# One row tile's last 8 blocks come in two small loads of their own, of 124 rows and of 4

## The chip, the cores and the metric

The kernel runs on one core of a Trainium2 chip. The metric is the time of one execution on the device, in microseconds; less is better. Before the change it is 111.08 us, the median of three runs (111.03 to 111.18).

## What is computed

Two matrices of features (`wfts` and `bfts`, each 1024 x 5120, float32) go through the same narrow layer of four outputs. The results are mixed by a column `stm` and run through two tiny layers:

```python
w = jnp.einsum('bf,of->bo', wfts, ft_w) + ft_b
b = jnp.einsum('bf,of->bo', bfts, ft_w) + ft_b
acc = stm * jnp.concatenate([w, b], axis=1) + (1.0 - stm) * jnp.concatenate([b, w], axis=1)
l1_x = jnp.clip(acc, 0.0, 1.0)
l2_x = jnp.clip(jnp.einsum('bi,oi->bo', l1_x, l1_w) + l1_b, 0.0, 1.0)
return jnp.einsum('bi,oi->bo', l2_x, l2_w) + l2_b
```

Nearly all bytes are the two matrices, 21 MB each, which are read once. The result is a column of 1024 numbers.

## The kernel before

The rows stand in 8 tiles of 128 (`TILES`), one row per partition; the 5120 features are 160 blocks (`BLOCKS`) of 32 columns (`Q`), so one block is 128 bytes of a row. On chip there are two buffers, `raw[0]` and `raw[1]`, which together hold one whole matrix: for the first side (`wfts`) `rows` views each of them as four whole tiles, tiles 0 to 3 in `raw[0]` and 4 to 7 in `raw[1]`. The second side (`bfts`) goes into the same buffers again, the first half of the features of all tiles into `raw[0]`, then the second half into `raw[1]`.

SyncE (SP) issues all the large loads, in this order: tile 0 of the first side in two halves (L205), tiles 1 to 7 in one load each of 128 rows x 20480 bytes (L207). Then it waits for `unit_done` 1, which says that TensorE has used up tiles 0 to 3, and issues 8 loads of the second side's first half (L210). After `unit_done` 2, with tiles 4 to 7 used up, it issues the 27 loads of `PIECES` (L213), which get smaller toward the end. At the end it stores the second half of the result (L217). ScalarE (ACT) issues four loads of parameters of 8 rows each (L252) and the store of the first half (L282). A load raises its semaphore by 16 once all of it has landed.

VectorE (DVE) transposes each tile in place, in 32 x 32 blocks. For the first side it makes two transposes of 128 x 2560 per tile (L313); ahead of a tile's first half it waits for `row_loaded` of that tile, for tile 0 for each half. For the second side it makes one per load (L304), each behind the wait for its load. TensorE multiplies the transposed blocks with the weights, laid out on a diagonal in `w_diag`, and adds up in PSUM. For the first side it takes four tiles at a time (L367): it starts when seven of their eight half-tiles are turned (`rows_turned`), goes on when the eighth is, and then raises `unit_done`. For the second side it follows in steps (L377), with the small layers of the first 512 rows between the last steps. The layers of the other 512 rows come behind the last product: mixing (L327), three short products (L403, L410, L417) and three short VectorE operations between them (L331, L333, L335).

Each engine does its work in the order in which the program has it; the semaphores are all waits between engines.

Of the kernel before, what the change touches and what calls it, by code (L numbers as in the profile page):

```python
# [10 lines left out]
P = 128  # L11
Q = 32
# [6 lines left out]
BLOCKS = FEATURES // Q  # L19
# [7 lines left out]


HALF_T = TILES // 2
HALVES = ((0, 40), (40, 40))  # L30
RANGES = ((0, 30), (30, 20), (50, 15), (65, 10), (75, 5))
PIECES = ([(0, 80, 0)] + [(first, blocks, t) for t in range(1, HALF_T) for first, blocks in HALVES]
          + [(first, blocks, t) for first, blocks in RANGES for t in range(HALF_T, TILES)])
FIRST_PIECES = 2 * HALF_T - 1


SPREAD = ((0, 20), (20, 20), (40, 20), (60, 10), (70, 10))
STEPS = (*((FIRST_PIECES - 1 + i, first, blocks, 0, HALF_T) for i, (first, blocks) in enumerate(SPREAD)),
         *((FIRST_PIECES + (i + 1) * HALF_T, first, blocks, HALF_T, HALF_T)
           for i, (first, blocks) in enumerate(RANGES)))  # L40
# [10 lines left out]

GROUPS = HALF_T
GN = Q
# [33 lines left out]
def evaluate(nc, wfts, bfts, small_in, out):  # L87
    feats = [x.rearrange("(t p) f -> p t f", p=P) for x in (wfts, bfts)]

    with ExitStack() as ctx:  # L90
# [6 lines left out]
        def sem(name):  # L97
            return ctx.enter_context(nc.semaphore(name))
# [37 lines left out]

        first_loaded = [sem(f"first_loaded{half}") for half in range(2)]
        row_loaded = [sem(f"row_loaded{t}") for t in range(1, TILES)]
        loaded = [sem(f"loaded{t}") for t in range(TILES)]
        tail_loaded = [sem(f"tail_loaded{k}") for k in range(len(PIECES))]  # L140
        small_in_place = sem("small_in_place")
# [46 lines left out]
        rows = [x[:].rearrange("p (t h) f -> p t (h f)", h=2) for x in raw]  # L188
        eye = small[:, S_EYE:S_EYE + Q]

        def repeat(part, times):
            k, m = part.shape
            return part.rearrange("k (a m) -> k a m", a=1).broadcast_to([k, times, m])
# [7 lines left out]
        @block.sync  # L201
        def _(sp):
            for half in range(2):
                part = slice(half * HALF_F, (half + 1) * HALF_F)
                sp.dma_start(rows[0][:, 0, part], feats[0][:, 0, part]).then_inc(first_loaded[half], 16)  # L205
            for t in range(1, TILES):
                sp.dma_start(rows[t // HALF_T][:, t % HALF_T], feats[0][:, t]).then_inc(row_loaded[t - 1], 16)  # L207
            sp.wait_ge(unit_done, 1)
            for t in range(TILES):
                sp.dma_start(raw[0][:, t], feats[1][:, t, 0:HALF_F]).then_inc(loaded[t], 16)  # L210
            sp.wait_ge(unit_done, 2)
            for i, (first, blocks, tile) in enumerate(PIECES):
                sp.dma_start(raw[1][:, tile, first * Q:(first + blocks) * Q],  # L213
                             feats[1][:, tile, HALF_F + first * Q:HALF_F + (first + blocks) * Q]
                             ).then_inc(tail_loaded[i], 16)
            sp.wait_ge(y_ready, 1)
            sp.dma_start(halves[1], y_out[1][:]).then_inc(stored, 16)  # L217
            sp.wait_ge(first_stored, 16)
            sp.wait_ge(stored, 16)
# [64 lines left out]
        @block.vector  # L284
        def _(dve):
            dve.wait_ge(small_in_place, SMALL_IN)
            nc.vector.tensor_copy(to_all[:], repeat(eye, NQ)).then_inc(to_all_set, 1)  # L287
            nc.vector.transpose(w_cols[:].rearrange("p b o c -> p (b o c)"),  # L288
                                small[:, S_W:S_W + W_BLOCKS * Q]).then_inc(w_turned, 1)
            dve.wait_ge(cols_spread, 1)  # L290
            nc.vector.tensor_copy(cols[:], p_cols[:, 0:C_END]).then_inc(cols_ready, 1)
            dve.wait_ge(cols_ready, 1)
            mask = cols[:, C_MASK:C_MASK + PAIRS]
            whole = [P, PAIRS, HID]
            dve.wait_ge(l1_turned, 1)
            nc.vector.tensor_tensor(l1_diag[:], mask.rearrange("p (g a) -> p g a", a=1).broadcast_to(whole),  # L296
                                    p_l1w[:, 0:HID].rearrange("p (a h) -> p a h", a=1).broadcast_to(whole),
                                    ALU.mult).then_inc(l1_ready, 1)
            nc.vector.tensor_scalar(l2_diag[:], mask, cols[:, C_L2W:C_L2W + 1], None,
                                    ALU.mult).then_inc(l2_ready, 1)  # L300

            def turn(side, first, blocks, tile):
                part = raw[side][:, tile, first * Q:(first + blocks) * Q]
                return nc.vector.transpose(part, part)  # L304

            for t in range(TILES):
                for half in range(2):
                    if t == 0:
                        dve.wait_ge(first_loaded[half], 16)
                    elif half == 0:  # L310
                        dve.wait_ge(row_loaded[t - 1], 16)
                    part = rows[t // HALF_T][:, t % HALF_T, half * HALF_F:(half + 1) * HALF_F]
                    nc.vector.transpose(part, part).then_inc(rows_turned, 1)  # L313
            for t in range(TILES):
                dve.wait_ge(loaded[t], 16)
                if t < TILES - 1:
                    turn(0, 0, HALF_B, t).then_inc(tiles_turned, 1)
                else:
                    turn(0, 0, HALF_B // 2, t).then_inc(tiles_turned, 1)
                    turn(0, HALF_B // 2, HALF_B // 2, t).then_inc(tiles_turned, 1)  # L320
            for i, piece in enumerate(PIECES):
                dve.wait_ge(tail_loaded[i], 16)
                turn(1, *piece).then_inc(tail_turned, 1)

            dve.wait_ge(b_summed, 1)
            dve.wait_ge(mix_ready, 2)
            nc.vector.tensor_tensor(mixed[1][:, N // 2:N], acc[1][:, N // 2:N], mix[1][:, N // 2:N],  # L327
                                    ALU.mult).then_inc(b_mixed, 1)

            dve.wait_ge(x1_sum, 1)  # L330
            nc.vector.tensor_scalar(x1[1][:], p_x1[1][:, 0:GN], 0.0, 1.0, ALU.max, ALU.min).then_inc(x1_ready, 1)  # L331
            dve.wait_ge(x2_sum, 1)
            nc.vector.tensor_scalar(x2[1][:], p_x2[1][:, 0:GN], 0.0, 1.0, ALU.max, ALU.min).then_inc(x2_ready, 1)  # L333
            dve.wait_ge(y_sum, 1)
            nc.vector.tensor_scalar(y_out[1][:], p_y[1][0:PAIRS, 0:GN], cols[0:PAIRS, C_L2B:C_L2B + 1], None,  # L335
                                    ALU.add).then_inc(y_ready, 1)
# [128 lines left out]
```

## Time and profile before

| | |
|---|---|
| median of three runs | 111.08 us (111.03 to 111.18) |
| the profiled execution's own time | 111.53 us |
| its span in the trace | 109.7 us |
| VectorE busy | 91.7 us (84%) |
| TensorE products busy | 52.9 us (48%) |
| TensorE weight loads busy | 44.6 us (41%) |
| ScalarE, GpSimd busy | 14.8, 8.1 us |
| moved by DMA | 42.20 MB, mean 385 GB/s |
| mean granted clock of TensorE | 0.876 |

The span runs from the first to the last instruction of the profiled execution, and all times in the trace count from its start. Busy time alone doesn't tell what sets the end; for that one reads which wait ends last. The views used below are: the page with its totals; the chain that ended last, followed back from the last instruction; an engine's instructions in order of time, with the idle time before them and what ended it; the issues of a line with the time from issue to landing; and the DMA packets of a stretch. In that last view "under 512 B" counts the packets smaller than 512 bytes. A data packet of the large loads is never that small, since a row of one load has at least 640 bytes.

### The profile page before, as it was taken

What the parts mean: (1) busy time and instruction counts of PE and PEld (TensorE: products, weight loads), DVE (VectorE), ACT (ScalarE), POOL (GpSimd) and SP (SyncE); (2) the same over time, 40 slices, a digit from 0 to 9 for tenths busy, and PEclk for the clock granted to TensorE, in tenths of its full rate; (3) what the DMA queues carried; (4) which work ended last, traced back from release to release, by engine and by line L of the source; (5) the groups of instructions that cost most, each with busy time, mean ns of one, the idle gap of its engine ahead of it and who ended that gap; (6) DMA issues with size and microseconds to landing.
All of it is one profiled execution on the core that took longest, in us unless ns stands there. A gap on an engine that the chain in (4) does not pass through costs nothing.

```text
span 109.7 us, 2657 instructions
## 1 busy us (share of the span) xinstructions
PE 52.9 (48%) x1236; PEld 44.6 (41%) x1236; DVE 91.7 (84%) x61; ACT 14.8 (13%) x20; POOL 8.1 (7%) x14
## 2 busy tenths in 40 slices
PE   0003920000039959000029995723989706998771
PEld 0004810000039958000029994702556305988550
DVE  0003599999999957989899999999999999999941
ACT  0404999900000000000000000010000000001000
POOL 8903000000000000000000000020000000001120
PEclk9999999999999999995555599679599985589999
DMA  3999999999999999999999999999999999999500
GB/s 71 388 432 466 418 426 455 418 440 448 388 455 426 431 440 396 446 418 411 422 422 418 417 429 420 426 417 429 412 412 411 412 406 405 397 396 387 166 4 1
DMA packets 6474, 42.20 MB, mean 385 GB/s; under 512 B 800, under 2 KB 2336, under 8 KB 4160
## 3 DMA queue, kind: packets, MB, share of 16 engines
q1 hardware_dynamic: 6368, 41.95, 92.4%
q8 instruction: 9, 0.15, 0.5%
q10 hardware_dynamic: 96, 0.10, 0.3%
q14 instruction: 1, 0.01, 0.0%
HBM read 42.04 MB, written 0.00 MB: 383 GB/s over the span
## 4 chain that ended last, share of the span: by engine, by line
DMA 53%; PE 25%; DVE 12%; SPq 4%; issue 3%; ACT 0%
DMA raw<-wfts 44%; PE acc L367 12%; PE acc L377 11%; DVE raw L304 9%; DMA raw<-bfts 9%; SPq L207 3%; DVE raw L313 3%; SPq L205 1%; PE p_x L403 0%; PE p_l1w L359 0%; PE p_x L410 0%; DVE mixed L327 0%; ACT b_sums L274 0%; PE p_y L417 0%; DVE y_out L335 0%
## 5 line engine op out<-in xcount | busy, mean ns | idle before, releaser
L313 DVE STREAM_TRANSPOSE raw<-raw 128x2560 f32<-128x2560 f32 x16 | 44.1, 2812 | 2.9 <-DMA raw<-wfts 2.9
L304 DVE STREAM_TRANSPOSE raw<-raw 128x2560 f32<-128x2560 f32 (+6 forms) x36 | 45.2, 1326 | 0.2 <-DMA raw<-bfts 0.2
L367 PE MATMUL acc<-raw,w_diag 128*32 128x128 f32 x640 | 23.9, 322 | 33.8 <-DVE raw L313 30.7
L367 PEld LDWEIGHTS acc<-raw,w_diag 128*32 128x32 f32 x640 | 22.4, 132 | 35.0 <-issue 21.2
L377 PE MATMUL acc<-raw,w_diag 128*32 128x128 f32 (+3 forms) x528 | 23.3, 339 | 10.0 <-DVE raw L304 8.9
L377 PEld LDWEIGHTS acc<-raw,w_diag 128*32 128x32 f32 x528 | 17.2, 127 | 15.8 <-DVE raw L304 10.5
L263 ACT COPY w_diag<-w_cols 32x640 f32<-32x640 f32 x8 | 10.4, 1349 | 0.2 <-DVE w_cols L288 0.2
L287 DVE COPY to_all<-small 32x128 f32<-32x128 f32 x1 | 0.2, 215 | 9.5 <-DMA small<-params 9.5
L272 ACT COPY w_sums<-acc 128x256 f32<-128x256 f32 x1 | 0.4, 372 | 49.9 <-PE acc L367 49.9
L342 PE MATMUL p_cols<-small,to_all 32*128 32x38 f32 x2 | 0.6, 402 | 9.9 <-DVE to_all L287 9.9
L236 POOL TENSOR_TENSOR mixed<-w_sums,mix 128x256 f32<-128x256 f32 x1 | 0.7, 724 | 62.0 <-ACT w_sums L272 62.0
L342 PEld LDWEIGHTS p_cols<-small,to_all 32*128 32x128 f32 x2 | 0.5, 308 | 9.8 <-DMA small<-params 9.8
L226 POOL MEMSET w_diag<- 128x5120 f32 x1 | 4.4, 4354 | 0.0
L274 ACT COPY b_sums<-acc 128x128 f32<-128x128 f32 x1 | 0.3, 266 | 26.3 <-PE acc L377 26.3
L238 POOL TENSOR_TENSOR mixed<-b_sums,mix 128x128 f32<-128x128 f32 x1 | 0.5, 455 | 25.8 <-ACT b_sums L274 25.8
L355 PE MATMUL acc<-part_row,ftb_all 1*128 1x256 f32 x4 | 2.0, 664 | 0.0
L254 ACT ACT_TABLE_LOAD x1 | 1.3, 1283 | 4.0 <-issue 4.0
L355 PEld LDWEIGHTS acc<-part_row,ftb_all 1*128 1x128 f32 x4 | 1.2, 330 | 0.2
L296 DVE TENSOR_TENSOR l_diag<-cols,p_l1w 128x128 f32<-128x128 f32 x1 | 0.3, 288 | 1.1 <-PE p_l1w L351 1.1
L348 PE MATMUL p_stm<-stm_by_tile,to_quarters 32*128 32x256 f32 x2 | 1.2, 699 | 0.0
L327 DVE TENSOR_TENSOR mixed<-acc,mix 128x128 f32<-128x128 f32 x1 | 0.3, 292 | 1.0 <-PE acc L377 1.0
L268 ACT ACTIVATE mix<-p_stm,cols 128x256 f32<-128x256 f32 x2 | 1.0, 560 | 0.0
(45 smaller groups left out, 14.4 us busy)
## 6 DMA issues: line engine op xcount, KB each, us to landing
raw<-wfts SPq DMA_DIRECT2D x7, 2560.0 KB, 30.7
raw<-bfts SPq DMA_DIRECT2D x9, 1280.0 KB, 21.1
raw<-bfts SPq DMA_DIRECT2D x6, 640.0 KB, 13.2
raw<-wfts SPq DMA_DIRECT2D x2, 1280.0 KB, 7.3
raw<-bfts SPq DMA_DIRECT2D x4, 480.0 KB, 16.7
raw<-bfts SPq DMA_DIRECT2D x4, 320.0 KB, 15.0
raw<-bfts SPq DMA_DIRECT2D x4, 240.0 KB, 12.2
raw<-bfts SPq DMA_DIRECT2D x4, 160.0 KB, 9.2
```

The costliest lines, as they stand in the source:

```text
L205: sp.dma_start(rows[0][:, 0, part], feats[0][:, 0, part]).then_inc(first_loaded[half], 16)
L207: sp.dma_start(rows[t // HALF_T][:, t % HALF_T], feats[0][:, t]).then_inc(row_loaded[t - 1], 16)
L226: nc.gpsimd.memset(w_diag[:], 0.0).then_inc(diag_zeroed, 1)
L254: nc.scalar.copy(to_pairs[:], stretch(eye[0:PAIRS, 0:PAIRS], HID)).then_inc(to_pairs_set, 1)
L263: nc.scalar.copy(diag[:, :, :, s], w_cols[:].rearrange("p b o c -> p c b o")).then_inc(w_ready, 1)
L304: return nc.vector.transpose(part, part)
L313: nc.vector.transpose(part, part).then_inc(rows_turned, 1)
L342: nc.tensor.matmul(p_cols[:, 0:C_MASK], to_all[:].rearrange("k a m -> k (a m)"), small[:, S_EYE:S_EYE + C_MASK], start=True, stop=True)
L348: nc.tensor.matmul(p_stm[:, 0:N], to_quarters[:].rearrange("k j q i -> k (j q i)"), stm_by_tile[:], start=True, stop=True).then_inc(stm_sp ...
L355: nc.tensor.matmul(acc[side][:, 0:N], ftb_all[:].rearrange("k a m -> k (a m)"), part_row[:], start=True, stop=False)
L367: done = nc.tensor.matmul(acc[0][j * Q:(j + 1) * Q, group * HALF_T * Q:(group + 1) * HALF_T * Q], w_diag[:, b].rearrange("p q s o -> p (q ...
L377: done = nc.tensor.matmul(acc[1][j * Q:(j + 1) * Q, tile * Q:(tile + tiles) * Q], w_diag[:, half * HALF_B + b].rearrange("p q s o -> p (q ...
```

## The change

Tile 2 of the first side is loaded without its last 8 blocks: its load now has 128 rows of 152 blocks (19456 bytes). The 8 blocks, 1024 bytes of each row, follow directly in two loads of their own, one for rows 0 to 123 and one for rows 124 to 127. Both raise a new semaphore `few_loaded` by 16. VectorE waits for 32 of it ahead of the second half of tile 2. All other loads, the data in the buffers and all products are as before.

```diff
--- before.py
+++ after.py
@@ -27,6 +27,11 @@
 
 
 HALF_T = TILES // 2
+
+
+FEW_TILE, FEW_BLOCKS, FEW_ROWS = 2, 8, 124
+FEW_FIRST = BLOCKS - FEW_BLOCKS
+
 HALVES = ((0, 40), (40, 40))
 RANGES = ((0, 30), (30, 20), (50, 15), (65, 10), (75, 5))
 PIECES = ([(0, 80, 0)] + [(first, blocks, t) for t in range(1, HALF_T) for first, blocks in HALVES]
@@ -136,6 +141,7 @@
 
         first_loaded = [sem(f"first_loaded{half}") for half in range(2)]
         row_loaded = [sem(f"row_loaded{t}") for t in range(1, TILES)]
+        few_loaded = sem("few_loaded")
         loaded = [sem(f"loaded{t}") for t in range(TILES)]
         tail_loaded = [sem(f"tail_loaded{k}") for k in range(len(PIECES))]
         small_in_place = sem("small_in_place")
@@ -204,7 +210,12 @@
                 part = slice(half * HALF_F, (half + 1) * HALF_F)
                 sp.dma_start(rows[0][:, 0, part], feats[0][:, 0, part]).then_inc(first_loaded[half], 16)
             for t in range(1, TILES):
-                sp.dma_start(rows[t // HALF_T][:, t % HALF_T], feats[0][:, t]).then_inc(row_loaded[t - 1], 16)
+                end = FEW_FIRST * Q if t == FEW_TILE else BLOCKS * Q
+                sp.dma_start(rows[t // HALF_T][:, t % HALF_T, 0:end], feats[0][:, t, 0:end]).then_inc(row_loaded[t - 1], 16)
+                if t == FEW_TILE:
+                    few = slice(end, BLOCKS * Q)
+                    for part in (slice(0, FEW_ROWS), slice(FEW_ROWS, P)):
+                        sp.dma_start(rows[0][part, t, few], feats[0][part, t, few]).then_inc(few_loaded, 16)
             sp.wait_ge(unit_done, 1)
             for t in range(TILES):
                 sp.dma_start(raw[0][:, t], feats[1][:, t, 0:HALF_F]).then_inc(loaded[t], 16)
@@ -309,6 +320,8 @@
                         dve.wait_ge(first_loaded[half], 16)
                     elif half == 0:
                         dve.wait_ge(row_loaded[t - 1], 16)
+                    elif t == FEW_TILE:
+                        dve.wait_ge(few_loaded, 32)
                     part = rows[t // HALF_T][:, t % HALF_T, half * HALF_F:(half + 1) * HALF_F]
                     nc.vector.transpose(part, part).then_inc(rows_turned, 1)
             for t in range(TILES):
```

## Rows read from the trace of the kernel before

**Rows 1.** the page: its first line and busy time of the engines
```profile
span 109.7 us, 2657 instructions
...
PE 52.9 (48%) x1236; PEld 44.6 (41%) x1236; DVE 91.7 (84%) x61; ACT 14.8 (13%) x20; POOL 8.1 (7%) x14
```

**Rows 2.** the chain that ended last: start us, us, what
```profile
5.33 48.65 DMA raw<-wfts
...
72.03 9.70 DMA raw<-bfts
```

**Rows 3.** VectorE in time: start, us, line, operation, [idle before, releaser]
```profile
12.61 27.38 DVE L313 STREAM_TRANSPOSE raw<-raw 128x2560 f32<-128x2560 f32 x10
41.81 5.57 DVE L313 STREAM_TRANSPOSE raw<-raw 128x2560 f32<-128x2560 f32 x2 [1.82 <-DMA raw<-wfts]
...
54.01 5.57 DVE L313 STREAM_TRANSPOSE raw<-raw 128x2560 f32<-128x2560 f32 x2 [0.53 <-DMA raw<-wfts]
...
81.74 23.19 DVE L304 STREAM_TRANSPOSE raw<-raw 128x2560 f32<-128x2560 f32 x27 [0.18 <-DMA raw<-bfts]
```

**Rows 4.** the issue of 47.9 by its line, then VectorE in time
```profile
DMA to landing us min/median/max: 30.7/30.7/30.7
...
78.66 2.90 DVE L304 STREAM_TRANSPOSE raw<-raw 128x1280 f32<-128x1280 f32 x2
```

**Rows 5.** the last load's issue by its line, then the last transpose
```profile
L213 SPq DMA_DIRECT2D raw<-bfts x1: 508/508/508, 97.7 to 97.7; - x1
...
DMA to landing us min/median/max: 6.7/6.7/6.7
...
104.63 0.30 DVE L304 STREAM_TRANSPOSE raw<-raw 128x160 f32<-128x160 f32 x1
```

**Rows 6.** the page: DMA queues, packets, MB, share of 16 engines
```profile
q1 hardware_dynamic: 6368, 41.95, 92.4%
q8 instruction: 9, 0.15, 0.5%
q10 hardware_dynamic: 96, 0.10, 0.3%
```

**Rows 7.** DMA packets of the stretches 32.85-33.75, 39.00-39.75 and 41.30-41.50
```profile
DMA packets 34, 0.37 MB, mean 410 GB/s; under 512 B 16, under 2 KB 16, under 8 KB 16
...
DMA packets 31, 0.33 MB, mean 437 GB/s; under 512 B 15, under 2 KB 15, under 8 KB 15
...
DMA packets 4, 0.06 MB, mean 307 GB/s; under 512 B 1, under 2 KB 1, under 8 KB 1
```

**Rows 8.** DMA queues between 38 and 40 us: the instruction queue
```profile
q8 instruction: 1, 0.02, 3.5%
```

**Rows 9.** DMA packets of the stretches 75.8-76.6, 76.6-77.7 and 77.9-78.25
```profile
DMA packets 43, 0.33 MB, mean 410 GB/s; under 512 B 11, under 2 KB 11, under 8 KB 11
...
DMA packets 47, 0.48 MB, mean 438 GB/s; under 512 B 0, under 2 KB 0, under 8 KB 0
...
DMA packets 19, 0.15 MB, mean 439 GB/s; under 512 B 4, under 2 KB 4, under 8 KB 4
```

**Rows 10.** stretches: engines' busy us; last are clock, DMA share and GB/s
```profile
12.60:41.80 29.20, 10.44 (x259) 9.86 (x261) 27.39 (x11) 9.43 (x9) 0.00 (x0) 1.00 1.00 430
...
54.00:72.00 18.00, 13.09 (x320) 12.04 (x320) 17.99 (x7) 0.00 (x0) 0.00 (x0) 0.69 1.01 422
...
98.00:101.00 3.00, 2.60 (x112) 2.33 (x100) 3.00 (x5) 0.27 (x1) 0.46 (x1) 1.00 1.06 397
```

**Rows 11.** tile 3's issue (chain), issues in time, landings of tile 3-4 issues
```profile
2.92 0.50 SPq L207
...
1.64 4.18 SPq L207 DMA_DIRECT2D raw<-wfts  x7
43.90 4.47 SPq L210 DMA_DIRECT2D raw<-bfts  x8
...
DMA to landing us min/median/max: 25.1/27.9/30.7
```

## The prediction

> **What bounds the kernel now.** Read the page first: the span is 109.7 us, VectorE (DVE) is busy 91.7 us of it, and TensorE, though second, 52.9 us [rows 1]. The chain of work that ended last then says which limit holds where. Up to 53.98 it is one long stretch of loading the first side, and after a transpose and a burst of products it is once more a load, the 9.70 us from an issue at 72.03 to its landing at 81.73 [rows 2]. A chain names one path only, so the third view is VectorE's own order in time. Its ten first transposes run without a break from 12.61, behind data that has long landed. Then it waits for a load three times, ahead of tiles 5, 6 and 7 of the first side, 1.82 us and twice 0.53 us (the row of tile 7 stands for both). From 54.01 it runs to 104.93 with one wait of 0.18 us at 81.74 [rows 3]. So the end is set by the landing of the first side's tile 7, and by every later landing that comes behind VectorE's pace.
>
> Those later landings come hardly ahead of it. The last load of the second side's first half was issued at 47.9 and took 30.7 us, so it landed at 78.6, and its transpose begins at 78.66 [rows 4]. The transpose of the next load waited for it [rows 3]. The last load of all, issued at 97.7, took 6.7 us and landed at 104.4, and the last transpose starts at 104.63 [rows 5]. VectorE and the loads run neck and neck for the last 50 us, and delaying any landing there by more than these margins (under 0.1, 0 and 0.2 to 0.3 us) delays the end.
>
> What is a landing made of? The 44 loads of the two sides have 128 rows each. The queue q1 carried 6368 packets: 44 x 128 rows and 44 x 16 small ones are 6336, and the store of 16 rows with its 16 small ones makes 6368. The queue q10 carried 96: the four parameter loads of 8 rows, then the other store, 4 x (8 + 8) + 16 + 16 [rows 6]. So each row is one packet, a load ends with one small packet for each DMA engine that takes part, and 128 rows use 16 engines, 8 rows only 8. A load has landed when the latest of its engines is through. The count of small packets shows how far these are apart. For tile 4 of the first side all 16 come within 0.9 us. For tile 5, 15 come between 39.00 and 39.75, and the last one only behind 41.3 [rows 7]. In that stretch lies one packet of the instruction queue, of 16 KB and some 1.1 us (3.5% of 16 engines over 2 us) [rows 8]: an engine that fetches instructions falls behind with its data. Nine such packets lie in the span [rows 6], five of them before 76 us, near 39, 46, 61, 67 and 74 (the first stands for them). And indeed of the last half-tile of the second side 11 small packets come between 75.8 and 76.6, none for the next 1.1 us, and then the other five, four of them between 77.9 and 78.25 [rows 9]. Each of the five fetches thus hit another engine, and the last five engines set every landing by more than 1 us over the other eleven.
>
> **What the change removes, adds and moves.** (1) Removed: 8 blocks, 1 KB of each of the 128 rows of tile 2's load. In the stage of large rows the engines moved 430 and 422 GB/s together [rows 10], 26.4 to 26.9 GB/s each. An engine loses 8 of its rows' 1 KB, 8192 B, which is 0.31 us.
>
> (2) Added: a load of 124 rows of 1 KB and one of 4. No row shows how 124 rows are shared out. The rows of this case show 128 rows on 16 engines, 16 on 16 and 8 on 8 [rows 6], always equal shares. Equal shares of 124 on at most 16 engines are 4 engines with 31 rows. Unequal ones are 16 engines with up to 8 rows. I take the four, because no load here has unequal shares. The four rows then are one for each of four engines. Such an engine reads 32 rows of 1 KB, 32768 B: 1.24 us at 26.4 GB/s. With rows of 1.3 to 1.9 KB the rate was 397 GB/s against 422 with 10 KB rows, 6% less [rows 10]; I take 8% for 1 KB, so 1.34 us. Less the 0.31 us of (1) the four engines fall back by 1.03 us, and the other twelve come forward by 0.31 us. The bounds: 0 for all, if 124 rows go over 16 engines, and +1.1 us if the small rows cost 12%.
>
> The Trainium skill has a rule for this, in DMA: Bandwidth & Descriptors, section "Why a DMA increments its semaphore by 16 and not by 1": a load issued by the sync or scalar queue is split over the largest number of engines up to 16 that divides its row counts, and those are the lowest-numbered ones. By that rule 124 rows go on 4 engines and the other four rows on the same 4, and the sum would be the one above; by the page's remark that another kind of queue splits such a load unevenly over 16 engines it would be close to nothing. The packets of the 8-row loads agree with the rule; on 124 rows no run here has shown anything.
>
> (3) SyncE issues two more loads ahead of tile 3's. Seven issues from 1.64 on took 4.18 us, 0.6 us each [rows 11], so the loads of tiles 3 to 7 are issued 1.2 us later, tile 3's at 4.1. The engines reach it when tile 2 has landed, at 21.9 (below), so this costs nothing. If that cover were gone it would cost the 1.2 us. The next issue waits for products until 43.90 [rows 11].
>
> (4) VectorE waits for the small loads before the second half of tile 2, its sixth transpose, which it reaches at 12.61 + 5 x 2.74 = 26.3 (ten take 27.38 us [rows 3]). Tile 3 was issued at 2.92 and lands 25.1 us later [rows 11], at 28.0; a tile of 2.62 MB takes 6.1 us at 430 GB/s [rows 10], so tile 2 lands at 21.9, and with 1.4 us more the small loads at 23.3, 3 us ahead. The wait itself is one more semaphore between two transposes that already run back to back with such waits in between; nothing. Tile 3 at 28.0 is used at 29.0 (six transposes), tile 4 at 34.1 is used at 34.5 (eight). With the four engines late, by 1.03 us less what they were ahead of the latest, tile 4 can hold VectorE by up to 0.7 us. That disappears in its wait of 1.82 us at 41.81 [rows 3]. TensorE's first group needs tiles 0 to 3 alone and isn't touched.
>
> (5) Tiles 5 to 7. The engine that sets them is 1.6 us behind the latest of the main group [rows 7]. If it isn't among the four it lands 0.31 us earlier, the four, 1.34 us closer to it, stay under its cover, and VectorE starts tile 7 at 53.70 instead of 54.01. If the engine of the second fetch (46 us) is among the four, tile 7 is late already; the end then comes out as in (6).
>
> (6) From 66 us on the picture turns. Every one of the five late engines lies within 0.5 us of the latest, four within 0.35 [rows 9]. One of them among the four gets 1.03 us on top, and lands the last half-tile 1.03 less 0 to 0.4 us later than now: with the four that are within 0.35, 0.7 to 1.0 us later; I take 0.85. VectorE has no slack there [rows 4], so it starts that transpose 0.85 us later, and the following load, which it waits for now [rows 3], too. From there on it runs through at its own pace, with margins as now, since both have moved alike. The 0.31 us gained at tile 7 is lost in the waiting.
>
> The sum: 111.53 us, the profiled execution's own time (its span of 109.7 us and 1.8 us around it), + 0.85 = 112.38. That execution is 0.45 us over the median of the three, so against the median 111.08 + 0.85 = 111.93 us.
>
> **The rivals.** Faster: four engines, but none of the five late ones is among them. Then all five are relieved of 8 KB. The latest of the eleven others is 1.6 us ahead of the latest of the five [rows 9], and of this 1.34 us go at most, so the late ones still set the landings, tile 7 and all landings come 0.31 us earlier, and VectorE, whose one remaining wait is for such a landing, ends 0.3 us earlier: 110.8 us. It decides at the last half-tile: a late engine among the four or not. If engines are hit without regard to their place, the chance that five different ones of 16 all miss a given four is (12 x 11 x 10 x 9 x 8)/(16 x 15 x 14 x 13 x 12) = 0.18. For it speaks nothing else; the profile's views don't number the engines.
>
> No change: 124 rows go over 16 engines unevenly, up to eight each. Each engine then reads what it read, 8 packets more, and the one with the fewest rows 4 KB (0.15 us) less, the four rows going elsewhere. That gives 110.95 to 111.15 us. Against it speak the equal shares of [rows 6].
>
> Worse than forecast: the latest engine itself is among the four, or an engine of the four is hit again by one of the four fetches after 76 us, when the last loads are only 0.3 us ahead [rows 5]: +1.0 to +1.3, 112.1 to 112.4 us.
>
> **How the numbers follow.** Four engines: 0.87, sixteen: 0.13. Of the first 0.82 has a late engine among the four: 0.71 for slower (0.55 near the forecast, 0.16 worse than it), and 0.16 for faster by 0.3 us. About 0.2%, 0.22 us, is what can be told from no change here, so the uneven split counts as the same, 0.13. Predicted is the likeliest case, 111.93 us; its own range is 111.6 to 112.4. The range of 8 in 10 has to reach to the unchanged case: 111.0 to 112.4 us.
>
> **What would show it.** q1 has 6368 + 128 + 8 = 6504 packets with four engines, 6368 + 140 + 8 = 6516 with sixteen for the 124 rows. The small packets of tile 3's load come in two groups over 1 us apart. Tile 7's transpose starts at 53.7. VectorE's own order in time then has new waits for loads of the second side between 66 and 82 us, 1.4 us in all (0.85, the 0.31 won before, and the 0.2 us that stand there now), and the last transpose starts near 105.5 in place of 104.63. The forecast is wrong if VectorE runs from 53.7 without such a wait (the faster case), or if q1's packets show 16 engines.

## The result, and the profile after

The changed kernel takes 111.53 us (median of six runs, 111.45 to 111.91), the one before 111.06 us (six runs, 110.96 to 111.18). The ratio is 1.0047, with a 95% interval of 1.003 to 1.0064: it is slower by 0.47 us. The profiled execution took 111.48 us with a span of 109.7 us. That of before had 111.53 us and the same span, 0.47 us over its own median of 111.06, so the two spans can't be set against each other as they are; the steps inside them can. The small products behind the last transpose are one place where the profiled execution of before was long: there 0.97 us passed between the last transpose's end and the product that the next VectorE instruction waits for, after the change 0.72 us.

VectorE's instructions in order of time, the view of [rows 3], of the changed kernel (its transposes have new line numbers, L326 for the first side and L315 for the second):

```profile
12.50 16.47 DVE L326 STREAM_TRANSPOSE raw<-raw 128x2560 f32<-128x2560 f32 x6
29.84 5.57 DVE L326 STREAM_TRANSPOSE raw<-raw 128x2560 f32<-128x2560 f32 x2 [0.86 <-DMA raw<-wfts]
35.93 5.57 DVE L326 STREAM_TRANSPOSE raw<-raw 128x2560 f32<-128x2560 f32 x2 [0.52 <-DMA raw<-wfts]
42.04 5.57 DVE L326 STREAM_TRANSPOSE raw<-raw 128x2560 f32<-128x2560 f32 x2 [0.54 <-DMA raw<-wfts]
48.14 5.57 DVE L326 STREAM_TRANSPOSE raw<-raw 128x2560 f32<-128x2560 f32 x2 [0.53 <-DMA raw<-wfts]
54.25 5.57 DVE L326 STREAM_TRANSPOSE raw<-raw 128x2560 f32<-128x2560 f32 x2 [0.54 <-DMA raw<-wfts]
59.74 22.08 DVE L315 STREAM_TRANSPOSE raw<-raw 128x2560 f32<-128x2560 f32 x9
82.03 23.12 DVE L315 STREAM_TRANSPOSE raw<-raw 128x2560 f32<-128x2560 f32 x27 [0.21 <-DMA raw<-bfts]
```

Before, the first wait came ahead of tile 5. Now VectorE waits for tile 3 already, at 29.84. From there the landings come in even steps of 6.10 us up to tile 7 at 54.25, in place of 54.01. Even steps mean that no instruction packet shows in them any more, as it did in the 1.82 us of [rows 3]: other engines, later than the one that it delayed, set all five landings. The wait at 81.74 is now at 82.03, and of the same length, 0.21 us instead of 0.18. So 0.24 us are lost by tile 7, 0.29 us by 82 us, and nothing more is lost on the way to the end. This accounts for 0.3 of the 0.47 us between the medians; the rest isn't to be seen in one execution of each.

The packets of the queue of the large loads, as in [rows 6]:

```profile
q1 hardware_dynamic: 6504, 41.95, 93.1%
```

6504 is what four engines for the 124 rows and four for the 4 rows make. The small packets of tile 3's load, counted in the stretches 26.9 to 27.9, 27.9 to 28.9 and 28.9 to 29.4 (before, all 16 came between 26.5 and 27.8):

```profile
DMA packets 34, 0.45 MB, mean 451 GB/s; under 512 B 12, under 2 KB 12, under 8 KB 12
...
DMA packets 18, 0.37 MB, mean 369 GB/s; under 512 B 0, under 2 KB 0, under 8 KB 0
...
DMA packets 18, 0.29 MB, mean 573 GB/s; under 512 B 4, under 2 KB 4, under 8 KB 4
```

Twelve engines are together and four more than 1 us behind. The same count for the last load of the second side's first half, in 75.9 to 77, 77 to 78 and 78 to 78.5, which answers to [rows 9]:

```profile
DMA packets 53, 0.47 MB, mean 428 GB/s; under 512 B 7, under 2 KB 7, under 8 KB 7
...
DMA packets 40, 0.40 MB, mean 399 GB/s; under 512 B 1, under 2 KB 1, under 8 KB 1
...
DMA packets 30, 0.23 MB, mean 451 GB/s; under 512 B 8, under 2 KB 8, under 8 KB 8
```

Seven are early and nine late by more than 1 us, where it was eleven and five. Nine is four and five: the instruction packets have fallen on five engines outside the four, and no engine carries both delays. What the engines moved while they read the small rows (the columns as in [rows 10]; GB/s is the last), before the change and after it:

```profile
20.00:23.00 3.00, 0.00 (x0) 0.00 (x0) 3.00 (x2) 2.10 (x3) 0.00 (x0) 1.00 1.02 437
23.00:26.00 3.00, 0.00 (x0) 0.00 (x0) 3.00 (x2) 0.00 (x0) 0.00 (x0) 1.00 1.01 437
```

```profile
20.00:23.00 3.00, 0.00 (x0) 0.00 (x0) 3.00 (x2) 1.99 (x3) 0.00 (x0) 1.00 1.09 367
23.00:26.00 3.00, 0.00 (x0) 0.00 (x0) 3.00 (x2) 0.00 (x0) 0.00 (x0) 1.00 0.96 403
```

Before, 437 GB/s in both stretches. After it 367 and 403, so (70 + 34) GB/s x 3 us = 0.31 MB were not moved, 0.7 us of all 16 engines. Such a stretch counts whole packets of 20 KB where they start, so its figure is rough. The landings are a second measure: the twelve small packets lie between 27.07 and 27.83, where the sixteen of before lay between 26.86 and 27.62. With 0.31 us less to read these engines are 0.2 us later, so they lost 0.5 us. Nothing in the forecast has this loss, 0.5 to 0.7 us.

### The profile page after: what moved, and what is told of

Same layout as the page of the kernel before. It is cut to its first block, busy times and chain, and to the rows that moved or that the text cites. A ratio compares the mean times of both kernels' runs of the same rounds, so it can differ in the third digit from the quotient of the medians.

```text
span 109.7 us, 2659 instructions
## 1 busy us (share of the span) xinstructions
PE 51.3 (47%) x1236; PEld 43.4 (40%) x1236; DVE 91.9 (84%) x61; ACT 14.8 (13%) x20; POOL 8.1 (7%) x14
## 3 DMA queue, kind: packets, MB, share of 16 engines
q1 hardware_dynamic: 6504, 41.95, 93.1%
HBM read 42.04 MB, written 0.00 MB: 383 GB/s over the span
## 4 chain that ended last, share of the span: by engine, by line
DMA 45%; PE 23%; SPq 13%; DVE 12%; issue 4%; ACT 0%
DMA raw<-wfts 35%; SPq L214 11%; PE acc L390 11%; PE acc L380 10%; DMA raw<-bfts 10%; DVE raw L315 9%; DVE raw L326 3%; SPq L218 1%; SPq L211 1%; PE p_x L416 0%; PE p_l1w L372 0%; PE p_x L423 0%; DVE mixed L340 0%; ACT b_sums L285 0%; PE p_y L430 0%
## 5 line engine op out<-in xcount | busy, mean ns | idle before, releaser
L326 DVE STREAM_TRANSPOSE raw<-raw 128x2560 f32<-128x2560 f32 x16 | 44.3, 2818 | 3.0 <-DMA raw<-wfts 3.0
L315 DVE STREAM_TRANSPOSE raw<-raw 128x2560 f32<-128x2560 f32 (+6 forms) x36 | 45.2, 1324 | 0.2 <-DMA raw<-bfts 0.2
L380 PE MATMUL acc<-raw,w_diag 128*32 128x128 f32 x640 | 23.1, 316 | 33.5 <-DVE raw L326 31.0
L380 PEld LDWEIGHTS acc<-raw,w_diag 128*32 128x32 f32 x640 | 21.9, 130 | 34.6 <-issue 21.6
L390 PE MATMUL acc<-raw,w_diag 128*32 128x128 f32 (+3 forms) x528 | 22.4, 327 | 12.0 <-DVE raw L315 10.7
L390 PEld LDWEIGHTS acc<-raw,w_diag 128*32 128x32 f32 x528 | 16.5, 122 | 17.4 <-DVE raw L315 12.1
L285 ACT COPY b_sums<-acc 128x128 f32<-128x128 f32 x1 | 0.3, 266 | 26.9 <-PE acc L390 26.9
(45 smaller groups left out, 14.4 us busy)
```

The source lines that it names most:

```text
L380: done = nc.tensor.matmul(acc[0][j * Q:(j + 1) * Q, group * HALF_T * Q:(group + 1) * HALF_T * Q], w_diag[:, b].rearrange("p q s o -> p (q ...
L390: done = nc.tensor.matmul(acc[1][j * Q:(j + 1) * Q, tile * Q:(tile + tiles) * Q], w_diag[:, half * HALF_B + b].rearrange("p q s o -> p (q ...
```

## The experiments

Two questions stood: whether it is the four engines' longer queue that costs, or this loss of rate, and where the loss comes from. Ratios are to the kernel before, run beside each of them.

**One load of 128 rows.** The small part alone, with all engines and the same wait of VectorE.

```diff
-                    for part in (slice(0, FEW_ROWS), slice(FEW_ROWS, P)):
-                        sp.dma_start(rows[0][part, t, few], feats[0][part, t, few]).then_inc(few_loaded, 16)
+                    sp.dma_start(rows[0][:, t, few], feats[0][:, t, few]).then_inc(few_loaded, 16)
...
-                        dve.wait_ge(few_loaded, 32)
+                        dve.wait_ge(few_loaded, 16)
```

> Tile 2's last 8 blocks come in one load of 128 rows of 1 KB instead of 124 + 4. Theory (the loss comes from the four engines that alone read the 124 rows): here each of 16 engines reads 8 of the small rows, q1 has 6368 + 144 = 6512 packets, tile 3's 16 small packets stay within 0.8 us, no stretch of the DMA falls to 351 GB/s, and the time is that of before, 111.06 +- 0.15 us. Rival (any split into 1 KB rows, or the added wait of VectorE, costs it): as slow as the changed kernel, 111.5 us.

Measured: ratio 1.0006 (0.999 to 1.0023). The rate in the stretches 20 to 23 and 23 to 26 us, with the packets of the queue:

```profile
q1 hardware_dynamic: 6512, 41.95, 92.9%
```

```profile
20.00:23.00 3.00, 0.00 (x0) 0.00 (x0) 3.00 (x2) 2.08 (x3) 0.00 (x0) 1.00 1.10 462
23.00:26.00 3.00, 0.00 (x0) 0.00 (x0) 3.00 (x2) 0.00 (x0) 0.00 (x0) 1.00 1.02 437
```

The 462 GB/s make up for 415 in the 3 us ahead of them; over 17 to 26 us the mean is 438 here, 437 before the change and 395 after it. So there is no loss of rate and none of time. Neither the rows of 1 KB, the extra issue, nor VectorE's new wait costs anything that can be measured.

**120 and 8 rows, and 64 and 64 rows.** Only the constant changes, `FEW_ROWS` 120 or 64.

```diff
-FEW_TILE, FEW_BLOCKS, FEW_ROWS = 2, 8, 124
+FEW_TILE, FEW_BLOCKS, FEW_ROWS = 2, 8, 120
```

> As the changed kernel, but 120 rows and 8 rows. Theory of equal shares: 120 rows go over 15 engines with 8 rows each, 8 rows over 8, so q1 has 6368 + 135 + 16 = 6519 packets, and no group of four falls back; one engine reads none of the 120 and comes 0.31 us forward. If that is the latest one, tile 7 starts up to 0.3 us earlier than the 54.01 of before, and the end is 0 to 0.2 us earlier: 110.9 to 111.1 us. Rival 1 (16 engines, unevenly): 6520 packets and the same time. Rival 2 (what costs is that an engine writes to partitions other than those that it writes in a load of 128 rows): the 15 shares don't coincide with those of 128 rows, the rate drops in that stretch as it does in the changed kernel though no engine has more bytes, and the time is 111.2 to 111.5 us.

> As the changed kernel, but the small part comes in two loads of 64 rows. Each of 16 engines reads 4 rows of each: q1 has 6368 + 160 = 6528 packets, and every engine has the bytes that it had in one load of 128 rows. Theory (what costs is that an engine writes to partitions that another one has in a load of 128 rows): a load of 64 rows can't give all 16 engines their own partitions, so there are collisions, the small packets of tile 3's load come 0.2 to 0.7 us later than the 27.3 to 28.0 of the kernel with one load of 128 rows, and the time is 111.3 to 111.6 us, though no engine has more to read. Rival (equal shares over 16 engines are enough): small packets as with one load, 111.1 to 111.25 us.

Measured: 120 and 8 rows 1.0036 (1.0021 to 1.005), 64 and 64 rows 1.0056 (1.0031 to 1.008). The packets of both are those of equal shares, 6519 for 15 engines and 8, and 6528 for 16 and 16. The queue and the rates of the kernel with 120 and 8 rows, then of the one with 64 and 64:

```profile
q1 hardware_dynamic: 6519, 41.95, 92.9%
```

```profile
20.00:23.00 3.00, 0.00 (x0) 0.00 (x0) 3.00 (x2) 2.03 (x3) 0.00 (x0) 1.00 1.05 394
23.00:26.00 3.00, 0.00 (x0) 0.00 (x0) 3.00 (x2) 0.00 (x0) 0.00 (x0) 1.00 0.99 423
```

```profile
q1 hardware_dynamic: 6528, 41.95, 92.7%
```

```profile
20.00:23.00 3.00, 0.00 (x0) 0.00 (x0) 3.00 (x2) 2.11 (x3) 0.00 (x0) 1.00 1.05 367
23.00:26.00 3.00, 0.00 (x0) 0.00 (x0) 3.00 (x2) 0.00 (x0) 0.00 (x0) 1.00 1.01 430
```

Both kernels are slower, as the second rival of the first expectation and the theory of the second had it; with 64 and 64 rows the loss is larger than was expected. With 64 and 64 rows each engine reads as many bytes as with one load of 128 rows, in rows of the same size, and all the same the rate falls: over 17 to 26 us the mean is 406 GB/s against 438. The small packets of tile 3's load show it too, those of one load of 128 rows in 26.8 to 27.5 us, then those of 64 and 64 rows in 27.4 to 28.2:

```profile
DMA packets 32, 0.33 MB, mean 468 GB/s; under 512 B 16, under 2 KB 16, under 8 KB 16
...
DMA packets 33, 0.35 MB, mean 435 GB/s; under 512 B 16, under 2 KB 16, under 8 KB 16
```

All sixteen are 0.5 to 0.6 us later. VectorE's order in time with 64 and 64 rows:

```profile
34.73 5.57 DVE L326 STREAM_TRANSPOSE raw<-raw 128x2560 f32<-128x2560 f32 x2 [0.23 <-DMA raw<-wfts]
...
54.17 5.57 DVE L326 STREAM_TRANSPOSE raw<-raw 128x2560 f32<-128x2560 f32 x2 [0.55 <-DMA raw<-wfts]
...
82.37 23.11 DVE L315 STREAM_TRANSPOSE raw<-raw 128x2560 f32<-128x2560 f32 x27 [0.21 <-DMA raw<-bfts]
```

Tile 7 starts at 54.17 and the wait that was at 81.74 is at 82.37, though no group of four engines is behind here (VectorE doesn't wait for tile 3 at all, and 0.23 us for tile 4). So the loss of rate is enough to make the kernel slower. What differs between one load of 128 rows and two of 64 is that there are two, and which engine reads which rows and writes to which partitions.

**Extra rows on own and on other partitions.** These kernels are the one before with all its loads, and add loads into a buffer that nobody reads. The first repeats the small part of the change, 124 and 4 rows. The others have eight loads of four rows (or two, or eight), each row 4 pieces of 1 KB, so that each reading engine has 32 KB more, as in the change. The Trainium skill says which engine writes where in a load of 128 rows (DMA: Bandwidth & Descriptors, section "The descriptor swizzle"): engine 0 has the partitions 0 to 3 and 32 to 35, the next one's begin 4 further, and the last eight engines have the partitions from 64 on in the same way. By that map and the rule that the prediction cites from the Trainium skill, a load of four rows that are 4 apart, from 0 to 15 or 32 to 47, puts each of the four lowest engines on its own partitions, and the same 64 partitions further up on those of four others. An engine's number is in no view here; that four engines carry each such load is seen in q1's 6528 packets, 8 x (16 + 4) more than before. Of the edit, the new buffer and semaphore are left out here, and SyncE's wait for the loads at the very end.

```diff
...
                 sp.dma_start(rows[t // HALF_T][:, t % HALF_T], feats[0][:, t]).then_inc(row_loaded[t - 1], 16)
+                if t == 2:
+                    for base in (0, 1, 2, 3, Q, Q + 1, Q + 2, Q + 3):
+                        sp.dma_start(scratch[base:base + 13:4].rearrange("p (c f) -> p c f", c=4),
+                                     feats[0][base:base + 13:4, t, 0:2048].rearrange(
+                                         "p (c f) -> p c f", c=4)[:, :, 0:256]).then_inc(extra_loaded, 16)
...
```

> The kernel before, with all its loads, and behind tile 2's load the 124 + 4 rows of 1 KB once more into a buffer that nobody reads; the kernel's other work is unchanged. Four engines get 32 KB more, on partitions that in a load of 128 rows belong to all 16 engines. Theory (partitions shared): the four fall back by 2.0 to 2.3 us (1.9 in the changed kernel, which takes 0.3 away), and the twelve by 0.4 to 1.0 us, with the same dip in GB/s; time + 0.4 to + 1.0 us on before, 111.5 to 112.1 us. Rival (each engine pays only for its own bytes): the twelve stay, the four fall back by 1.35 us, time as before.

> The kernel before, and behind tile 2's load 32 KB more for each of four engines in rows of 1 KB as in the previous kernel, but in eight loads of four rows whose partitions (4 apart, 0 to 15 and 32 to 47) are each engine's own in a load of 128 rows. Into a buffer that nobody reads. Theory (partitions shared): now the twelve engines don't lose anything, the four fall back by 1.2 to 1.5 us and stay ahead of the engines that instruction packets have delayed, and the time is that of before, 111.0 to 111.2 us. Rival (small rows on few engines slow everybody): the twelve fall back by 0.4 us or more as in the kernel with the rows across, and the time rises by the same 0.4 us or more.

Measured: the rows across 1.0075 (1.0054 to 1.0096), on own partitions 0.9996 (0.9981 to 1.001). The rates, the rows across first, then on own partitions:

```profile
20.00:23.00 3.00, 0.00 (x0) 0.00 (x0) 3.00 (x2) 2.15 (x3) 0.00 (x0) 1.00 1.03 355
23.00:26.00 3.00, 0.00 (x0) 0.00 (x0) 3.00 (x2) 0.00 (x0) 0.00 (x0) 1.00 1.01 406
```

```profile
20.00:23.00 3.00, 0.00 (x0) 0.00 (x0) 3.00 (x2) 2.13 (x3) 0.00 (x0) 1.00 1.01 419
23.00:26.00 3.00, 0.00 (x0) 0.00 (x0) 3.00 (x2) 0.00 (x0) 0.00 (x0) 1.00 1.00 430
```

And the small packets of tile 3's load on own partitions, in 26.8 to 27.7 and 28 to 29 us:

```profile
DMA packets 29, 0.35 MB, mean 387 GB/s; under 512 B 12, under 2 KB 12, under 8 KB 12
...
DMA packets 27, 0.47 MB, mean 471 GB/s; under 512 B 4, under 2 KB 4, under 8 KB 4
```

Here too four engines are behind, with twelve where they were. VectorE's waits for tile 3 and for tile 7:

```profile
29.46 5.57 DVE L321 STREAM_TRANSPOSE raw<-raw 128x2560 f32<-128x2560 f32 x2 [0.40 <-DMA raw<-wfts]
...
53.91 5.57 DVE L321 STREAM_TRANSPOSE raw<-raw 128x2560 f32<-128x2560 f32 x2 [0.37 <-DMA raw<-wfts]
```

Tile 3 has landed at 29.46 instead of 28.0, so its latest engine is 1.4 us late, as far as 32 KB in small rows take (1.34 us). By tile 7 this is no more than what the delayed engines have, and the kernel is as fast as before. 32 KB more on four engines cost nothing, since the engines that instruction packets delay are as late anyway. Nor do eight small loads more cost anything by themselves. The same bytes across cost 0.75%; there the twelve small packets come between 27.4 and 28.3 us, 0.6 to 0.7 us later than on own partitions, as the theory had it. Then the twin of the kernel on own partitions, which differs in one tuple alone. The tuple picks the rows of the matrix as well as the partitions, since the extra rows are read with the same numbers:

```diff
-                    for base in (0, 1, 2, 3, Q, Q + 1, Q + 2, Q + 3):
+                    for base in (64, 65, 66, 67, 96, 97, 98, 99):
```

> As the kernel with the extra rows on the four engines' own partitions (0 to 15, 32 to 47), and the same eight loads of four rows and 4 x 1 KB, but to partitions 64 to 79 and 96 to 111, which in a load of 128 rows belong to four other engines. Nothing else differs. Theory (an engine that writes to another's partitions takes from that one's rate): now eight engines fall back by 1 us or more in the small packets of tile 3's load, the four that read the extra rows and the four whose partitions these are, and the other eight stay. One of the engines delayed by instruction packets is likely among them, so the time rises, by 0.3 to 1.3 us: 111.4 to 112.4 us. Rival (the partitions don't matter): four engines fall back by 1.3 us as with their own partitions, twelve stay, time 111.1 +- 0.15 us.

Measured: 1.0118 (1.0101 to 1.0136). So it matters which rows and partitions the four engines have, with everything else equal. But the rest is not as expected. The small packets of tile 3's load, in 26.8 to 27.7, 28 to 29 and 29 to 30.5 us:

```profile
DMA packets 17, 0.35 MB, mean 387 GB/s; under 512 B 0, under 2 KB 0, under 8 KB 0
...
DMA packets 30, 0.37 MB, mean 369 GB/s; under 512 B 12, under 2 KB 12, under 8 KB 12
...
DMA packets 36, 0.66 MB, mean 437 GB/s; under 512 B 4, under 2 KB 4, under 8 KB 4
```

The expectation had eight engines that stay before 27.7. None does: all twelve come more than a microsecond later, and the four readers behind them. Tile 3 starts at 30.67, where it was 29.46 on own partitions, 1.2 us later:

```profile
30.67 5.57 DVE L321 STREAM_TRANSPOSE raw<-raw 128x2560 f32<-128x2560 f32 x2 [1.48 <-DMA raw<-wfts]
```

My theory, in which only the engines that share partitions lose, fell with this. Two new ones were that one collision holds up all engines as long as it lasts, or that the loss grows with the number of colliding engines. Half as many rows per load tell them apart (`base + 5:4` for `base + 13:4`), with a control on own partitions.

> As the kernel with the extra rows on other engines' partitions, but the eight loads have two rows each: two engines read 32 KB more, to the partitions 64 to 71 and 96 to 103, which belong to two other engines. With four and four, all sixteen fell back by 1.3 us or more, against the theory, which had eight stay. Theory A (a collision anywhere holds up all engines for as long as it lasts): all sixteen fall back again by 1.0 to 1.4 us in tile 3's small packets, the two readers by about 2.5; time + 1.0 to + 1.4 us, 112.1 to 112.5 us. Theory B (what all lose grows with the number of colliding engines): the fourteen or twelve others fall back by half of before, 0.6 to 0.7 us; time + 0.5 to + 0.7 us, 111.6 to 111.8 us. Theory C (only the engines that collide lose): four late ones, twelve stay.

> The control for the previous run: the same eight loads of two rows to the partitions 0 to 7 and 32 to 39, which in a load of 128 rows are the reading engines' own. All theories: two engines fall back by 1.2 to 1.4 us in tile 3's small packets, fourteen stay within 27.2 to 28.1 us, and the time is that of before, 111.0 to 111.25 us. If the others fall back here too, eight small loads cost by themselves and the comparison of own and other partitions has to be made anew.

Measured: two engines on others' partitions 1.0127 (1.0095 to 1.016), on their own 1.0009 (0.9995 to 1.0024). Small packets in the same three stretches, on others' partitions, then, for the first two stretches, on own ones:

```profile
DMA packets 21, 0.43 MB, mean 478 GB/s; under 512 B 0, under 2 KB 0, under 8 KB 0
...
DMA packets 31, 0.35 MB, mean 348 GB/s; under 512 B 14, under 2 KB 14, under 8 KB 14
...
DMA packets 34, 0.66 MB, mean 437 GB/s; under 512 B 2, under 2 KB 2, under 8 KB 2
```

```profile
DMA packets 32, 0.37 MB, mean 410 GB/s; under 512 B 14, under 2 KB 14, under 8 KB 14
...
DMA packets 29, 0.55 MB, mean 553 GB/s; under 512 B 2, under 2 KB 2, under 8 KB 2
```

Fourteen engines are again more than a microsecond later with only two that write elsewhere, and stay with the same loads on own partitions. Half the bytes cost as much, so the loss doesn't grow with the number of engines that write elsewhere. Of the theories that leaves A, with its time of 112.1 to 112.5 us for a measured 112.58. But A's other half, that a collision costs as long as it lasts, holds for these two kernels alone. In the kernel with the rows across four engines read 32 KB elsewhere as well, and the twelve others lost 0.6 to 0.7 us, not 1.3. With 64 and 64 rows each engine reads 8 KB of small rows, 0.31 us, and all lost 0.5 to 0.6 us. Another measure is how many bytes other engines write to one engine's partitions: 32 KB in the two kernels that lost 1.3 us, about 8 KB at most in these. No run tells what sets the size of the loss.

**An engine that is late twice.** The forecast's price was that of an engine which is among the four and also fetches instructions. The extra rows on own partitions, for eight engines (`base + 29:4`):

> As the kernel with extra rows on own partitions, but the eight loads have eight rows each, so eight engines read 32 KB more each, on their own partitions. Instruction packets never fell on the four lowest engines in the kernels so far. Theory (an engine that is hit twice, by extra bytes and by an instruction packet, carries both delays to the end): the eight fall back by 1.3 us; if instruction packets fall on one of the engines 4 to 7 before 76 us, it comes to the last load of the second side's first half 1.0 to 1.3 us later than any does in the kernel before (78.6), and the time rises by 0.9 to 1.3 us: 112.0 to 112.4 us. Rival (no engine is hit twice): time as before, 111.0 to 111.2 us.

Measured: 1.0136 (1.0121 to 1.0151). VectorE's order in time from the second side on:

```profile
59.39 22.08 DVE L312 STREAM_TRANSPOSE raw<-raw 128x2560 f32<-128x2560 f32 x9
81.64 9.81 DVE L312 STREAM_TRANSPOSE raw<-raw 128x2560 f32<-128x2560 f32 x6 [0.18 <-DMA raw<-bfts]
92.46 13.86 DVE L312 STREAM_TRANSPOSE raw<-raw 128x1280 f32<-128x1280 f32 x21 [1.00 <-DMA raw<-bfts]
```

Up to 92 us there is nothing new. The small packets of the last load of the first half, in 75.9 to 76.5 and 77.2 to 78.2 us, show why:

```profile
DMA packets 26, 0.24 MB, mean 393 GB/s; under 512 B 3, under 2 KB 3, under 8 KB 3
...
DMA packets 52, 0.40 MB, mean 399 GB/s; under 512 B 13, under 2 KB 13, under 8 KB 13
```

Three engines are early and thirteen late, eight and five: the first five instruction packets missed all eight. Then VectorE waits 1.00 us for one load. The last two issues up to that load, from issue to landing, show which instruction packet it was:

```profile
L220 SPq DMA_DIRECT2D raw<-bfts x2: 432/432/433, 75.1 to 75.6; - x2
...
DMA to landing us min/median/max: 14.4/15.7/16.9
```

The load before lands at 89.5 (75.1 + 14.4), after 14.4 us as in the kernel before. The one that VectorE waits for lands just ahead of 92.46 (75.6 + 16.9, both rounded), where it took 15.5 us before. Between the two landings lies the instruction packet near 90 us, the seventh; the sixth, near 84, had no such effect. That the seventh fell on one of the eight is what this wait suggests, an engine's number is in no view. The time was above what was expected (+ 1.5 us for + 0.9 to + 1.3), and the place was another. An engine that is late twice would then cost what the forecast says, 1 us or more; with four engines it didn't occur in any trace here.

**Twice as many blocks.** `FEW_BLOCKS` 16 in the changed kernel.

> The changed kernel with 16 blocks in place of 8 in the two small loads, rows of 2 KB. Theory: the four engines read 64 KB in it and fall back by 3.5 to 4 us (1.8 with 8 blocks), now well behind the engines that instruction packets delay; tile 7 starts at 55.9 to 56.4 and every later landing is set by the four: time + 1.9 to + 2.4 us on before, 113.0 to 113.5 us. Rival (only the rate lost by all engines together counts, about 0.3 us with 8 blocks): twice that, 111.7 us.

Measured: 1.0234 (1.0214 to 1.0254), 113.73 us against 111.14. VectorE waits 3.00 us for tile 3 where it waited 0.86 with 8 blocks, and tile 7 starts 2.1 us later than with 8:

```profile
32.01 5.57 DVE L326 STREAM_TRANSPOSE raw<-raw 128x2560 f32<-128x2560 f32 x2 [3.00 <-DMA raw<-wfts]
...
56.39 5.57 DVE L326 STREAM_TRANSPOSE raw<-raw 128x2560 f32<-128x2560 f32 x2 [0.52 <-DMA raw<-wfts]
```

The time is 0.2 us above the upper end of what was expected, 113.5 us, and far from the rival's 111.7. With 64 KB on each, the four engines set every landing alone.

## Why the prediction was right or wrong

**What bounds it, right.** The loss by tile 7 (0.24 us) reaches the end as it is. Margins of landings stayed as small as [rows 4] and [rows 5] have them.

**(1) and the twelve engines, wrong.** They were to come 0.31 us forward. They did not: the twelve small packets of tile 3's load come 0.2 us later than before. The loss takes the 0.31 us and 0.2 us more.

**(2) Four engines, right; how far they fall back, wrong.** Step (2) priced an engine by its own bytes, 1.03 us. Tile 3's landing moved from 28.0 to 29.8, that is by 1.8 us. With the same 32 KB in addition, and on their own partitions, the latest falls back by 1.4 us, against 1.34 us in the step. The 0.5 us that the twelve lost and the step's 1.03 us make 1.5 of the 1.8 us, with the rate's 0.7 us it is 1.7; the rest isn't explained. The step's working was good for an engine on its own partitions; the term that was missing, put at nothing without a word, is what the split costs all engines together. The trace of before could not show it, since there each engine has the same rows and partitions in every load of 128 rows.

**(3) and (4), the issues and VectorE's wait, right; what the wait of 1.82 us takes in, not quite.** One load of 128 rows has the wait and costs nothing (1.0006). VectorE was held at tile 3 by 0.86 us already, where step (4) had it held only at tile 4, and 0.5 us per tile from there. The wait at 41.81 took in all of it but 0.23 us: tile 5 starts at 42.04. One thing was not foreseen: an issue of SyncE took 9.9 us from 5.7 on, longest in the group of the two last issues (min, median, max in ns), still ahead of its load's turn:

```profile
L214 SPq DMA_DIRECT2D raw<-wfts x2: 2952/6429/9906, 5.7 to 15.6; - x2
```

**(5) Tile 7, wrong.** 53.70 was forecast, 54.25 came. The four did not stay under the cover of the latest engine, because they fell back by 1.8 and not by 1.03 us. And that cover wasn't relieved of 0.31 us, since the engines outside the four came later too. With 64 and 64 rows, where no four are behind, tile 7 starts at 54.17, so this alone is enough for 0.16 of the 0.24 us.

**(6) A late engine among the four, wrong.** This was the step that gave 0.85 us. The counts of seven and nine show five late engines beside the four and none in both. The new waits of 1.4 us between 66 and 82 us are not there; there is one of 0.21 us. By the forecast's own rivals, this left the faster case, 110.8 us, and it is the loss of all engines, in no case of the forecast, that turned it into 111.53 us. That slower was right is luck, and so is a size within a factor of two, 0.85 us for 0.47: both came for another reason than given. The chance of 0.18 for five engines that all miss four was worked out as if each packet could fall anywhere. The kernels don't bear this out: with four engines, and even with eight, the first five packets missed them. By the same working the chance that five miss eight is 0.01.

**The rivals.** That 124 rows go over 16 engines (the rival of no change) is excluded by 6504 packets, in agreement with the rule cited from the Trainium skill; 120 rows gave 15 engines, as it has it.

## What to carry to other kernels

Count the packets of a load to see how many engines carry it, and don't stop there: ask also whether each engine still has the rows and partitions that it has in the loads around it. Where all engines are saturated, a load of 64, 120 or 124 rows cost 0.4 to 0.6% here that the same bytes in 128 rows did not, even with equal shares on all 16 engines. And bytes were free on four engines that others were later than, on their own partitions; on eight engines they cost 1.36%, since an instruction packet seems to have fallen on one that was late already.

## What the runs showed of the hardware

Two engines that read 32 KB each of the rows of two others, into their partitions, held up all sixteen by more than 1 us. With four engines it was no more than that (1.2 us at tile 3), and with own rows and partitions the other engines lost nothing. In every one of these comparisons the rows of the matrix that an engine reads change together with the partitions that it writes to. So it isn't shown that the writes are what collides; the reads are a rival that no run excludes. Extra loads that read the rows 0 to 15 and write them to the partitions 64 to 79, and the reverse, would tell. The Trainium skill tells something alike of DMA between cores (DMA: Bandwidth & Descriptors, section "Back-pressure in remote DMA"): a destination port that is full clogs the way for other engines too. These runs show a delay of that kind for loads from memory into one core, but only the delay and not its way; why the other engines wait stays open. That the first five instruction packets fell on none of the engines that got extra rows, and the seventh on one of eight, is what the counts and the late wait suggest, and isn't explained either.
